# Attention's last unit: each bank's context divided on VectorE straight from its denominators

**Trace summary.** The page is one execution under the profiler, slowest core; times in us unless marked ns, Lnnn a source line. Parts: engine busy times, 40 slices in busy tenths (PEclk is TensorE's granted clock), DMA queues, the critical chain, the costliest instruction groups (busy, mean ns, idle before and its releaser), DMA issues.

```text
span 2474.9 us, 48140 instructions
## 1 busy us (share of the span) xinstructions
PE 2315.3 (94%) x20347; PEld 1280.3 (52%) x20437; DVE 1349.9 (55%) x2058; ACT 857.3 (35%) x1380; POOL 672.8 (27%) x483
## 2 busy tenths in 40 slices
PE   6898969999999996979799999999999999999998
PEld 4454437777777763434344444444444544444443
DVE  6544256666776640666766666666666669200010
ACT  3211106777777773233323333332333322100000
POOL 2432221222222221343423333333333300100000
PEclk9999978999999998989899999999999999999999
DMA  4322132122112202211332332233132276803100
GB/s 170 133 77 80 34 74 90 35 53 53 44 37 53 48 18 64 83 68 69 94 77 61 76 77 78 60 86 77 52 85 64 70 206 143 275 34 126 35 34 34
DMA packets 118390, 193.58 MB, mean 78 GB/s; under 512 B 16352, under 2 KB 83680, under 8 KB 115264
## 3 DMA queue, kind: packets, MB, share of 16 engines
q1 hardware_dynamic: 118176, 190.50, 27.1%
HBM read 139.86 MB, written 50.07 MB: 77 GB/s over the span
## 4 chain that ended last, share of the span: by engine, by line
PE 45%; DVE 2%; SPq 1%; DMA 1%; issue 1%; ACT 0%; DVEq 0%; ACTq 0%
PE d_ps L1166 31%; PE d_ps L1192 14%; SPq L1060 1%; DVE wos L1513 1%; DVE region L1524 1%; DMA d_zn<-in_down_sz 1%; DMA held<-h_rows 0%; SPq L1044 0%; DVE wos L1503 0%; DVE wos L1501 0%; DVE wos L1518 0%; DVE d_o_st L1531 0%; SPq L1037 0%; DVE region L1691 0%; ACT region L1343 0%
## 5 line engine op out<-in xcount | busy, mean ns | idle before, releaser
L807 DVE TENSOR_REDUCE b_mpart<-b_m 128x4 f32<-128x512 f32 x576 | 357.4, 686 | 176.0 <-PE b_m L697 175.9
L1166 PE MATMUL d_ps<-region,d_wc 128*128 128x512 f16 (+1 forms) x1848 | 405.7, 382 | 12.3 <-ACT wos L1294 8.1
L1166 PE MATMUL d_ps<-region,held 128*128 128x512 f16 (+1 forms) x1848 | 400.7, 379 | 0.0
L753 ACT ACTIVATE region<-b_st,k_score 128x512 f32<-128x512 f32 x576 | 349.6, 697 | 88.2 <-PE b_st L684 87.4
L1166 PEld LDWEIGHTS d_ps<-region,d_wc 128*128 128x128 f16 (+1 forms) x1848 | 186.0, 101 | 229.7 <-issue 19.4
L1166 PEld LDWEIGHTS d_ps<-region,held 128*128 128x128 f16 (+1 forms) x1848 | 185.0, 100 | 213.8
L697 PE MATMUL b_m<-b_kst,b_qst 96*128 96x128 f16 x2304 | 230.4, 226 | 30.4 <-DMA b_kst<-k_rows 20.6
L715 PE MATMUL b_av<-region,held 128*32 128x128 f32 x4608 | 233.7, 275 | 0.0
L715 PE MATMUL b_av<-region,b_ones 128*32 128x128 f32 x4608 | 231.4, 273 | 0.0
L684 PE MATMUL b_st<-b_qst,b_kst 98*128 98x512 f16 x576 | 219.2, 385 | 5.9 <-ACT region L753 5.7
L697 PEld LDWEIGHTS b_m<-b_kst,b_qst 96*128 96x128 f16 x2304 | 174.7, 100 | 85.4 <-DVE b_mpart L807 17.4
(11 more groups left out here) (197 smaller groups left out, 2771.9 us busy)
## 6 DMA issues: line engine op xcount, KB each, us to landing
b_qst<-q_rows SPq DMA_DIRECT2D x48, 256.0 KB, 4.2
wos<-in_gu_sz SPq DMA_DIRECT2D x40, 256.0 KB, 6.8
h_rows<-d_xin SPq DMA_DIRECT2D x40, 256.0 KB, 2.6
h_rows<-d_x SPq DMA_DIRECT2D x40, 256.0 KB, 3.0
d_zn<-in_gu_sz SPq DMA_DIRECT2D x36, 256.0 KB, 6.8
a_xin<-in_x SPq DMA_DIRECT2D x16, 512.0 KB, 5.6
q_rows<-a_rhl SPq DMA_DIRECT2D x64, 128.0 KB
region<-den_rows SPq DMA_DIRECT2D x64, 128.0 KB, 2.7
```

The lines of the kernel that those rows point to most:

```text
L753: nc.scalar.activation(p32[:, G % RING, :], ST[G % ST_RING][:], ACT.Exp, scale=K.k_score[:, u // 4:u // 4 + 1]).then_inc(exp_done, 1)
L807: nc.vector.tensor_reduce(mpart[:, :, l, s - base(l)], M[G % M_RING][:].rearrange("p (h c) -> p h c", h=GQ), AX.X, ALU.max).then_inc(m_red, 1)
L1166: last = nc.tensor.matmul(bank(e, j)[0:w, :], wc[c % 2][:, j, a, k, 0:w], K.X[:, 4 * b:4 * b + 4, FACTOR[j], x, k, :], start=(j in OPENS a ...
```

**Timings so far.**

| | before |
|---|---|
| median of 3 runs | 2474.8 us (2473.24 to 2476.46) |
| the profiled execution's own time | 2476.59 us |
| its span | 2474.9 us |
| PE busy (TensorE matmul) | 2315.3 us, 94% |
| DVE busy (VectorE) | 1349.9 us, 55% |
| ACT busy (ScalarE) | 857.3 us, 35% |
| POOL busy (GpSimd) | 672.8 us, 27% |
| mean granted TensorE clock | 0.973 |

**Computes.**

```python
# x is (2, 1024, 1024); 32 query heads, 8 key heads, head size 32
qg = q.reshape(b, HKV, G, t, DH)
scores = jnp.einsum('bhgtd,bhkd->bhgtk', qg, k) / math.sqrt(DH)
scores = jnp.where(causal, scores, finfo.min)
attn = jax.nn.softmax(scores, axis=-1)
ctx = jnp.einsum('bhgtk,bhkd->bhgtd', attn, v)
y = ctx.transpose(0, 2, 1, 3).reshape(b, t, E) @ Wo.T
x = x + layernorm(y)
# then x + layernorm(ffn(layernorm(x))), with 4-bit weights dequantised on the chip
```

**Modification.** For the last unit (`FINAL`) the route by DMA and DRAM and the GpSimd steps are taken out. At the end of each of its four banks VectorE inverts the 128x256 denominators where they stand in PSUM, multiplies the values by them, ScalarE copies the high half, and VectorE subtracts for the low half. TensorE's next use of a PSUM buffer in that unit waits for the multiply and no longer for ScalarE's copies. In the tail, TensorE's wait for the constants moves from the start of its program to its first transposes.

```diff
@@ attention, SyncE
-            for u in range(UNITS + 1):
+            for u in range(UNITS):
@@ attention, TensorE, weigh
-                if first:
+                if first and bank - 2 < FINAL * 4:
                     wait(pe, den_ok, bank - 1)
+                elif first:
+                    pe.wait_ge(l_cu, bank - 1 - FINAL * 4)
@@ attention, ScalarE
+            def last_high(a):
+                act.wait_ge(l_cu, a + 1)
+                nc.scalar.activation(context_of(FINAL, 0)[:, 2 * a:2 * a + 2, :],
+                                     by_tile(cu[:, FINAL % 2, :])[:, 2 * a:2 * a + 2, :], ACT.Copy).then_inc(l_hi, 1)
...
                 for u, a in bank_ended(g - 1):
-                    empty(u, a)
+                    if u < FINAL:
+                        empty(u, a)
+                    else:
+                        last_high(a)
...
-                if q == 0 and 0 < u <= UNITS:
+                if q == 0 and 0 < u < UNITS:
                     high(u - 1)
@@ attention, VectorE
+            def last_context(a):
+                bank = FINAL * 4 + a
+                dve.wait_ge(av_done, FINAL * BB + base(2 * a + 2))
+                dve.wait_ge(m_all, UNITS)
+                wait(dve, l_cu, a)
+                inverse = mpart[:].rearrange("p h t k -> p (h t k)")
+                nc.vector.reciprocal(inverse, AV[bank % 2][:, 1, :, :].rearrange("p t n -> p (t n)")).then_inc(l_inv, 1)
+                dve.wait_ge(l_inv, a + 1)
+                here = cu[:, FINAL % 2, a * 2 * P:(a + 1) * 2 * P]
+                nc.vector.tensor_tensor(here, AV[bank % 2][:, 0, :, :].rearrange("p t n -> p (t n)"), inverse, ALU.mult)\
+                    .then_inc(l_cu, 1)
+                dve.wait_ge(l_hi, a + 1)
+                nc.vector.tensor_tensor(context_of(FINAL, 1)[:, 2 * a:2 * a + 2, :], by_tile(here),
+                                        context_of(FINAL, 0)[:, 2 * a:2 * a + 2, :], ALU.subtract).then_inc(l_lo, 1)
...
-                if q == 0 and 0 < u <= UNITS:
+                if q == 0 and 0 < u < UNITS:
                     invert(u - 1)
+                for u, a in bank_ended(g - 1):
+                    if u == FINAL:
+                        last_context(a)
@@ attention, GpSimd
-                if q == 0 and 0 < u <= UNITS:
+                if q == 0 and 0 < u < UNITS:
                     normalise(u - 1)
-                if q == 2 and 0 < u <= UNITS:
+                if q == 2 and 0 < u < UNITS:
                     low(u - 1)
@@ tail, TensorE
-            pe.wait_ge(const_ok, 2)
-
             def transposes(i):
+                if i == 0:
+                    pe.wait_ge(const_ok, 2)
                 pe.wait_ge(zn_ok, i + 1)
```

More of the change, by code:

```diff
@@ L602, in phase_attention @@
         wo_hi, wo_lo = sem("wo_hi"), sem("wo_lo")
+        l_inv, l_cu, l_hi, l_lo = sem("l_inv"), sem("l_cu"), sem("l_hi"), sem("l_lo")
+        FINAL = UNITS - 1
         block = ctx.enter_context(nc.Block())
@@ L775, in high @@
                 nc.scalar.activation(context_of(u, 0), by_tile(cu[:, u % 2, :]), ACT.Copy).then_inc(c_hi, 1)
-            for g in range(FIRST, LAST + 5):
+            def last_high(a):
+                act.wait_ge(l_cu, a + 1)
+                nc.scalar.activation(context_of(FINAL, 0)[:, 2 * a:2 * a + 2, :],
+                                     by_tile(cu[:, FINAL % 2, :])[:, 2 * a:2 * a + 2, :], ACT.Copy).then_inc(l_hi, 1)
+            for g in range(FIRST, LAST + 1):
                 st = blocks_of(g)
@@ L824, in invert @@
                 nc.vector.reciprocal(rden32[:], den32[:]).then_inc(d_inv, 1)
-            for g in range(FIRST, LAST + 4):
+            def last_context(a):
[12 more added lines that the diff above has]
+                                        context_of(FINAL, 0)[:, 2 * a:2 * a + 2, :], ALU.subtract).then_inc(l_lo, 1)
+            for g in range(FIRST, LAST + 1):
                 m = blocks_of(g + MAX_LEAD)
@@ L865, in low @@
                     .then_inc(c_lo, 1)
-            for g in range(0, LAST + 5):
+            for g in range(0, LAST + 1):
                 for G, u, s in blocks_of(g):
```

**Predicted.** The prediction took TensorE to bound the kernel, with its 16.98 us gap on the path. It summed 13.6 (gap) + 2.7 (clock) - 2.0 (ScalarE) = 14.3 us saved, rounded down to 2461.0 us, range 2456.5 to 2466.5.

**After the run.** Run time stayed within half a per cent, down by 0.28%.

| | before | changed |
|---|---|---|
| median (lowest to highest), 8 runs each | 2475.87 us (2473.24 to 2477.25) | 2468.81 us (2466.18 to 2470.42) |
| ratio to before, 95% interval | | 0.9972 (0.9961 to 0.9983) |
| the profiled execution's own time | 2476.59 us | 2466.18 us |
| its span | 2474.9 us | 2464.5 us |
| PE busy | 2315.3 us | 2315.5 us |

The kernel is faster by 7.1 us, 0.28%. 2468.81 us lies above that range.

What follows compares the result with a forecast made beforehand.

Steps and rivals of the forecast that it cites:

- The gap: Between attention's last matmul and the tail's first: shrinks from 16.98 us to 3.4 us, saving 13.6 us.
- The reciprocal of 256 columns: VectorE's step in the gap's short chain: estimated at 1.65 us, from 164 ns for one column and 345 ns for 32.
- GpSimd's constants: At the tail's start, TensorE's first matmul came 1.0 us late behind them; without them the barrier adds about 0.4 us.
- ScalarE's wait: Last unit's first three banks: ScalarE waits in order for VectorE, three times 1.8 us, about 2 us reaching TensorE.
- The tail's clock: At the tail's start: a gap of 3.4 us should not lower the clock, giving back 2.7 us.
- The sum: Whole kernel: 13.6 + 2.7 - 2.0 = 14.3 us saved, rounded down to a forecast of 2461.0 us.
- faster by over 0.2%: Whole kernel's time: chance 0.90, against 0.07 for within 0.2% and 0.03 for slower.
- The rival that was named: Last unit's four banks: PSUM reciprocals over 5 us each eat the saving, time 2476 us; no chance of its own given.

**Why it gained half of what was forecast.**

**The main cause.** The change shortened TensorE's gap between attention and the output projection from 16.98 to 3.51 us, and lengthened attention's last unit by 6.29 us, from 31.09 to 37.38 us: 13.47 - 6.29 - 0.08 = 7.1 us, the measured 7.1 us. The unit grew because ScalarE, which executes its program in order, was made to wait for VectorE's reciprocal and multiply at each of the unit's first three banks, ahead of exponentials that TensorE needs. With only those three copies moved behind the exponentials, and VectorE's work left whole, the unit took 30.79 us and the kernel 2459.49 us, against 37.37 us and 2467.69 us for the changed kernel on the same chip.

The Trainium skill, in "TensorE: Matmul & The Clock Gate", section "Architectural detail: the array is 16× 32×32, not 1× 128×128", calls ScalarE and VectorE strict FIFO, that is, first in, first out. The trace agrees for ScalarE: at the first bank the exponentials started behind a copy that had waited 2.47 us, though they didn't need it.

**The gap: right.** It was forecast at 3.4 us and measured 3.51 us. The reciprocal of 256 columns, which the forecast put at 1.65 us from the times for 1 and for 32 columns, took 1.757 us; the multiply, the copy and the subtraction took 0.42 us each. Taking GpSimd's constants out of TensorE's way helped as forecast: TensorE starts 0.33 us behind the last operation, where it was 1.02 us.

**ScalarE's wait: mechanism right, size wrong. This is the step that failed most.** The forecast saw that ScalarE would take about 2.5 us instead of 0.7 us from the end of a bank to the copy's end (2.66 us at the first bank), 1.8 us more at three banks, and wrote "I expect about 2 us to reach TensorE". The unit grew by 6.3 us. Two things made the difference:

- The waiting itself was 3.0 us and not 2: TensorE's waits for ScalarE in the unit rose from 4.2 to 7.2 us. Only at the first bank did ScalarE wait for a transfer before (1.22 us), and there TensorE's idle time grew least, from 0.63 to 1.30 us; at the second and third bank it grew from 0.35 us to 1.75 and 1.30 us. TensorE waited for ScalarE 15 times in the unit before too, which leaves little slack to take up a delay.
- The idle time lowered TensorE's clock. Two steps of weighting ran at the 1.2 GHz level instead of 2.4 GHz, 4.31 and 4.49 us where 2.82 us is normal. With five matmuls whose result nothing uses put into each of the three waits, and ScalarE's waits kept, the clock stayed at full speed and the unit took 34.10 us: the clock's part is 3.3 us. The two stretches at half speed stand in all four traces that have these idles, and in none of the three in which the idles were filled or the copies moved. The forecast had considered the clock only behind the gap.

**The tail's clock: wrong.** "A gap of 3.4 us should not lower the clock, which gives back 2.7 us" was argued from before, where the clock stood at full speed until 5.4 us after the last matmul. After the change it fell about 2.4 us after the last matmul (956.28 us; the stretch from 958 to 960 us has a mean of 0.66), and the first 96 matmuls took 23.50 us as before. Nothing was given back. The size was right: with matmuls filling the gap these 96 took 20.72 us, 2.8 us less, and the tail kept that lead up to its last transposes. Whether it reaches the end of the kernel isn't settled: with the gap filled, two sets of runs gave ratios of 0.9966 and 0.9959 to the kernel before, against 0.9972 for the changed kernel, with intervals that overlap, and behind the last transposes the two traces are 1 to 2 us longer than those of the changed kernel.

**The sum.** The forecast's 14.3 us (13.6 for the gap, 2.7 for the tail's clock, less 2.0 for ScalarE) less a further 4.3 us for the unit, and less the 2.7 us for the clock, is 7.3 us, against 7.1 us measured. That the kernel would be faster by over 0.2% did come about by the median, 0.28%, though the interval reaches down to 0.17%. The time came out above the range because both missed terms pointed the same way, and both came from idle time of TensorE that the forecast took to be harmless.

**The rival that was named** (a reciprocal of over 5 us that eats the saving) did not occur, as the reciprocal took 1.757 us. It pointed at the right place, though: ScalarE held at the banks' ends.

Left open: why the tail gains 0.7 us between its first and its last transposes, also in the other traces of changed kernels (TensorE's waits for tiles that VectorE normalises there fell from 30.2 to 28.3 us, while its busy time rose from 180.07 to 181.23 us), and why the clock lasted through the same gap of 3.51 us in one trace.

**What to carry to other kernels.**

When work is moved from the end of a stage into its course, look for who waits in order ahead of work that the bottleneck needs. Place the dependent step (here a copy) where its input is ready by then: moving three copies behind three exponentials each was worth about as much, 6.6 us in the unit, as the whole change had given. Price an idle stretch of TensorE not by its length alone but with the half-clock time that may follow it, 1.5 and 1.7 us in the two cases of the last unit here, and don't take the time that one long gap left the clock up as a margin for a short one.

**What was unexpected of the hardware.**

- The granted clock fell to 0.50 without any long gap. Twice in the last unit, after idles of 1.30, 0.19 and 0.19 us that lay close together between dense stretches, most of the next step of weighting ran at half speed. After the second bank, idles of 1.75, 0.19 and 0.19 us did not lower it. The three idles and the two stretches at half speed were the same in four traces in which ScalarE's waits stood and nothing filled them: two of the changed kernel and two with matmuls only in the gap ahead of the tail.
- The same gap of 3.51 us ahead of the tail lowered the clock in the changed kernel (twice) and with the copies moved, but not with the idle stretches of the unit filled. Where it fell, it fell 2.2 to 2.4 us after attention's last matmul. In the kernel before it took 5.4 us of idleness. The Trainium skill, in "TensorE: Matmul & The Clock Gate", section "What's actually happening", says that the chip judges recent activity in a window that runs freely and isn't set by the kernel, so that the point at which the clock changes varies from run to run. These traces agree in so far as equal gaps ended differently, and no run here shows the window.
- VectorE's fp32 reciprocal from PSUM costs 1757 ns for 256 columns, where one of a single column costs 164 ns: (1757 - 164) / 255 = 6.2 ns a column. It takes four times as long as the 424 ns of a multiply of that width.
